# The last image's expert weights on chip and picked by number, and ten tiles of the image before placed behind its bias product

**Profiler page.** One profiled execution on the slowest core, in us unless ns is written; L12 is line 12 of the kernel. 1 busy time (PEld: TensorE's weight loads), 2 busy tenths in 40 slices (PEclk: granted clock), 3 DMA queues, 4 the chain that ended last, 5 costly groups with the idle time before them and its releaser, 6 DMA issues.

```text
span 1409.7 us, 51058 instructions
## 1 busy us (share of the span) xinstructions
PE 1061.3 (75%) x22444; PEld 845.8 (60%) x22444; DVE 814.4 (58%) x1609; ACT 786.2 (56%) x1435; POOL 674.7 (48%) x640
## 2 busy tenths in 40 slices
PE   4586868877778769988887779987878777883390
PEld 3565646565567558874576467864766555682290
DVE  5767676767658464565578364556785483433131
ACT  2766666676666536665575535665774463551060
POOL 2755555665545753456455743357457650005304
PEclk9697988998997879997898989999987899997595
DMA  7302121320002223531112125521112201546472
GB/s 160 93 23 52 63 52 62 63 68 22 23 22 59 68 72 113 165 102 42 40 27 86 44 78 158 160 70 30 37 38 83 78 18 32 143 129 193 120 205 58
DMA packets 150525, 111.11 MB, mean 79 GB/s; under 512 B 44010, under 2 KB 131875, under 8 KB 149795
## 3 DMA queue, kind: packets, MB, share of 16 engines
q1 hardware_dynamic: 146210, 99.47, 25.5%
q0 software_dynamic: 4096, 8.40, 2.0%
HBM read 84.17 MB, written 23.66 MB: 76 GB/s over the span
## 4 chain that ended last, share of the span: by engine, by line
PE 54%; ACT 16%; DVE 13%; issue 8%; SPq 3%; POOL 2%; DMA 2%; another core or an unknown queue 1%; POOLq 0%; DVEq 0%; ACTq 0%
PE ps L868 14%; PE ps L852 10%; PE ps L1100 6%; PE ps L876 5%; PE ps L1113 5%; ACT xsb L1242 5%; DVE asb L1574 4%; ACT asb L1260 2%; DVE region L1797 2%; DMA ring<-in_L_ffn_W 2%; DVE xsb L1551 2%; PE ps L825 2%; PE ps L1022 2%; DVE ysb L1565 1%; ACT xsb L1236 1%
## 5 line engine op out<-in xcount | busy, mean ns | idle before, releaser
L743 POOL TENSOR_TENSOR ysb<-ysb,rw 128x576 f32<-128x576 f32 x300 | 337.5, 1146 | 372.0 <-DVE ysb L1565 371.8
L852 PE MATMUL ps<-xsb,ysb 64*64 64x96 f32 x11008 | 345.2, 272 | 102.3 <-issue 30.4
L852 PEld LDWEIGHTS ps<-xsb,ysb 64*64 64x64 f32 x11008 | 286.5, 150 | 176.6 <-issue 104.5
L1242 ACT ACTIVATE xsb<-xsb,pick 128x576 f32<-128x576 f32 (+1 forms) x480 | 336.2, 750 | 5.2
L1574 DVE COPY asb<-ps 128x960 f32<-128x960 f32 (+1 forms) x208 | 216.0, 1045 | 130.3 <-PE ps L868 118.7
L732 POOL TENSOR_TENSOR ysb<-rw,count 128x576 f32<-128x576 f32 (+1 forms) x150 | 174.4, 1163 | 98.6 <-PE ps L852 97.9
L868 PE MATMUL ps<-asb,vd 32*32 32x258 f32 x8192 | 200.4, 392 | 17.5 <-issue 13.6
L1251 ACT ACTIVATE osp<-ps 128x258 f32<-128x258 f32 x128 | 43.0, 443 | 268.2 <-PE ps L868 268.2
L1327 ACT ACTIVATE region<-ps,b_col 128x128 f32<-128x128 f32 x368 | 105.0, 370 | 143.2 <-PE ps L1100 143.1
L868 PEld LDWEIGHTS ps<-asb,vd 32*32 32x32 f32 x8192 | 125.5, 104 | 81.7 <-issue 49.7
L1551 DVE TENSOR_TENSOR xsb<-rw,ps 128x576 f32<-128x576 f32 (+1 forms) x150 | 108.5, 723 | 77.7 <-PE ps L852 54.7
(11 more groups left out here) (260 smaller groups left out, 1175.6 us busy)
## 6 DMA issues: line engine op xcount, KB each, us to landing
ring<-in_L_ffn_W SPq DMA_DIRECT2D x154, 256.0 KB
vd<-group_values SPq DMA_DIRECT2D x128, 128.0 KB, 2.7
asb<-in_L_ffn_W SPq DMA_DIRECT2D x30, 256.0 KB
set_rows<-ring SPq DMA_DIRECT2D x4, 1376.0 KB, 6.7
rw<-set_rows SPq DMA_DIRECT2D x30, 172.0 KB
group_values<-region SPq DMA_DIRECT2D x32, 128.0 KB, 3.6
region<-sorted_rows SPq DMA_DIRECT2D x8, 512.0 KB, 4.4
expert_rows<-region SPq DMA_DIRECT2D x8, 512.0 KB
```

Source lines behind the costliest of these rows:

```text
L743: pl.tensor_tensor(ysb[:, ch % DEPTH, 0:sets, u, :], ysb[:, ch % DEPTH, 0:sets, NU - 1, :], rows_of(ig)[:, 2 + u, first:first + sets].rear ...
L852: last = pe.matmul(ps[64 * j:64 * j + 64, bank + i, NV * GRID * q:NV * GRID * (q + 1)], ysb[rows, ch % DEPTH, col, :, :].rearrange("p u y ...
L1242: act.activation(xsb[:, ch % DEPTH, 0:sets, v, :], xsb[:, ch % DEPTH, 0:sets, NV - 1, :], ACT.Relu, bias=pick[:, v:v + 1], scale=-1.0).the ...
```

**Starting point.**

| what | value |
|---|---|
| time, median of 3 (lowest to highest) | 1357.23 us (1356.03 to 1357.27) |
| span of the profiled execution | 1409.7 us |
| share of the span: PE, PEld, DVE, ACT, POOL | 75%, 60%, 58%, 56%, 48% |
| last image's attention with the late image's 23 tiles, about 1182 to 1277 us | PE busy 40.72 of 48 us, then 37.24 of 47 us |
| last bias product, 16 matmuls | 1276.24 us, 1.75 us long |
| its sorted rows on chip | 1327.81 us |
| its tiles, about 1328 to 1376 us | PE busy 46.89 of 48 us |
| VectorE's copy of one tile's result in the tail, mean | 290 ns |
| gather, addition and store behind them | 1376 to 1410 us |

**Task.**

```python
def _L1_ffn_ref(x, Wr, br, ln_g, ln_b, W1, b1, W2, b2):     # x: 4 images x 1024 tokens x 128
    logits = xt @ Wr + br                                   # 8 experts
    probs = softmax(logits)
    top_p, top_idx = top_k(probs, 2)
    weights = top_p / top_p.sum(axis=-1, keepdims=True)
    xn = layernorm(xt)
    xe = xn[None] * ln_g[:, None, :] + ln_b[:, None, :]
    h = gelu(einsum('end,edh->enh', xe, W1) + b1[:, None, :])    # W1: 8 x 128 x 512
    y = einsum('enh,ehd->end', h, W2) + b2[:, None, :]           # W2: 8 x 512 x 128
    sel = take_along_axis(y_tok, top_idx[:, :, None], axis=1)
    out = (weights[:, :, None] * sel).sum(axis=1)
```

**Patch.** The ring of the last image goes from twelve slots to four, and these lie in the convolution's buffers. As soon as the last convolution sum is done, SyncE loads all eight experts' weights (4 MB) into the memory that held eight of the twelve slots. VectorE reads the number of each tile's expert and copies its weights, 128 x 1024 values, from there to the ring: the first four in slot 57, the others behind each tile's copy. The last image's sorted rows and turned rows get buffers of their own, so their load no longer waits for the late image's store. Of the late image's 23 tiles, 13 stand in tail slots 2 to 37 and ten (13 to 22) in tail slots 43 to 54, behind the bias product; its gather and addition move back by five and two slots. The turning of the last image's rows waits for those ten tiles.

```diff
@@ -95,8 +94,11 @@
 LATE = B - 2
-LATE_TILE_SLOTS = tuple(SLOTS + 2 + 5 * i // 3 for i in range(ROWS + 1))
-LATE_PICK_SLOT, LATE_ADD_SLOT, LATE_LAST_SLOT = SLOTS + 53, SLOTS + 72, SLOTS + 82
+LATE_SPLIT = 13
+LATE_TILE_SLOTS = tuple(SLOTS + (2 + 38 * i // LATE_SPLIT if i < LATE_SPLIT else 43 + 5 * (i - LATE_SPLIT) // 4)
+                        for i in range(ROWS + 1))
+LATE_PICK_SLOT, LATE_ADD_SLOT, LATE_LAST_SLOT = SLOTS + 58, SLOTS + 74, SLOTS + 84
+TAIL_WEIGHT_SLOT = 57
 assert len(TILE_SLOTS) == ROWS + 1 and len(TURN_ROWS_SLOTS) == TURNS
@@ -117,7 +119,7 @@
 tiles_loaded_0 tiles_loaded_1 tiles_loaded_2 tiles_turned tiles_scaled
-ring_0 ring_1 ring_2 ring_3 ring_4 ring_5 ring_6 ring_7 ring_8 ring_9 ring_10 ring_11
+ring_0 ring_1 ring_2 ring_3 experts_resident tail_weights_copied
 hidden_summed hidden_ready expert_summed expert_copied expert_stored rows_picked rows_added image_stored
@@ -334,10 +336,24 @@
         rows_in = region[:, REGION - ROWS * C:REGION].rearrange("p (i c) -> p i c", i=ROWS)
-        rows_out = rows_in
         assert at[0] <= REGION - ROWS * C
-        tail_ring = asb[:, :, :, :].rearrange("p x i n -> p (x i n)")[:, 0:(TAIL_RING - RING) * 2 * HID]\
-            .rearrange("p (r w n) -> p r w n", r=TAIL_RING - RING, w=2)
+        last_rows = x_flat[:, 0:ROWS * C].rearrange("p (i c) -> p i c", i=ROWS)
+        last_xsT = x_flat[:, ROWS * C:ROWS * (C + P)].rearrange("p (i n) -> p i n", i=ROWS)
+        resident = asb[:, :, :, :].rearrange("p x i n -> p (x i n)")[:, 0:E * 2 * HID]\
+            .rearrange("p (e w n) -> p e w n", e=E, w=2)
+        tail_ring = tuple(buffer.rearrange("p (w n) -> p w n", w=2) for buffer in (
+            vd[:, 0, :, :].rearrange("p x c -> p (x c)"), vd[:, 1, :, :].rearrange("p x c -> p (x c)"),
+            osp[:, 0, :, :, :].rearrange("p i u n -> p (i u n)")[:, 0:2 * HID],
+            osp[:, 1, :, :, :].rearrange("p i u n -> p (i u n)")[:, 0:2 * HID]))
+
+        def rows_of_tile(b, i):
+            return rows_in[:, i, :] if b < B - 1 else last_rows[:, i, :]
+
+        def row_chunk(b, q):
+            return (rows_in if b < B - 1 else last_rows)[:, CHUNKS[q]:CHUNKS[q + 1], :]
+
+        def turned_rows(b, i):
+            return xsT[:, i, :] if b < B - 1 else last_xsT[:, i, :]
 
@@ -414,16 +430,13 @@
 
-            size = RING if b < B - 1 else TAIL_RING
-            r = i % size
-            woven = (B - 1) * len(range(r, ROWS, RING)) if r < RING else 0
-            return r, (b * len(range(r, ROWS, RING)) if b < B - 1 else woven) + i // size + 1
-
-        def ring_part(r, w):
-            return ring[:, r, w, :] if r < RING else tail_ring[:, r - RING, w, :]
-
-        ring_loaded = (s.ring_0, s.ring_1, s.ring_2, s.ring_3, s.ring_4, s.ring_5, s.ring_6, s.ring_7, s.ring_8,
-                       s.ring_9, s.ring_10, s.ring_11)
+            r = i % RING
+            return r, b * len(range(r, ROWS, RING)) + i // RING + 1
+
+        def ring_part(b, i, w):
+            return ring[:, i % RING, w, :] if b < B - 1 else tail_ring[i % RING][:, w, :]
+
+        ring_loaded = (s.ring_0, s.ring_1, s.ring_2, s.ring_3)
         tiles_loaded = (s.tiles_loaded_0, s.tiles_loaded_1, s.tiles_loaded_2)
@@ -563,25 +576,32 @@
                     sp.wait_ge(s.tiles_ready, b + 1)
-                if i >= (RING if b < B - 1 else TAIL_RING):
-                    sp.wait_ge(s.expert_summed, ROWS * b + i - (RING if b < B - 1 else TAIL_RING) + 1)
+                if i >= RING:
+                    sp.wait_ge(s.expert_summed, ROWS * b + i - RING + 1)
                 elif b:
                     sp.wait_ge(s.expert_summed, ROWS * b)
-                if r == RING:
-                    sp.wait_ge(s.out_summed, IMAGES_GROUPS)
                 e = sp.value_load(owner_no[0:1, b % 2, i:i + 1], min_val=0, max_val=E - 1)
-                sp.dma_start(ring_part(r, 0), t_in["L1_ffn_W1"][bass.ds(e, 1), :, :].rearrange("e d h -> d (e h)"))\
+                sp.dma_start(ring_part(b, i, 0), t_in["L1_ffn_W1"][bass.ds(e, 1), :, :].rearrange("e d h -> d (e h)"))\
                   .then_inc(ring_loaded[r], 16)
-                sp.dma_start(ring_part(r, 1).rearrange("p (j d) -> p j d", j=HJ),
+                sp.dma_start(ring_part(b, i, 1).rearrange("p (j d) -> p j d", j=HJ),
                              t_in["L1_ffn_W2"][bass.ds(e, 1), :, :].rearrange("e (j p) d -> p (e j) d", p=P))\
...
 
+            def load_experts():
+
+                sp.wait_ge(s.out_summed, IMAGES_GROUPS)
+                for e in range(E):
+                    sp.dma_start(resident[:, e, 0, :], t_in["L1_ffn_W1"][e]).then_inc(s.experts_resident, 16)
+                    sp.dma_start(resident[:, e, 1, :].rearrange("p (j d) -> p j d", j=HJ),
+                                 t_in["L1_ffn_W2"][e].rearrange("(j p) d -> p j d", p=P))\
+                      .then_inc(s.experts_resident, 16)
+
             def load_rows(b):
                 sp.wait_ge(s.rows_sorted, 16 * TOP * NT * (b + 1))
-                if b:
+                if b and b < B - 1:
                     sp.wait_ge(s.expert_stored, 16 * 3 * b)
                 for q in range(3):
-                    sp.dma_start(rows_in[:, CHUNKS[q]:CHUNKS[q + 1], :],
+                    sp.dma_start(row_chunk(b, q),
                                  sorted_dram.rearrange("(i p) c -> p i c", p=P)[:, CHUNKS[q]:CHUNKS[q + 1], :])\
@@ -590,18 +610,17 @@
                 sp.dma_start(expert_dram.rearrange("(i p) c -> p i c", p=P)[:, CHUNKS[q]:CHUNKS[q + 1], :],
-                             rows_out[:, CHUNKS[q]:CHUNKS[q + 1], :]).then_inc(s.expert_stored, 16)
+                             row_chunk(b, q)).then_inc(s.expert_stored, 16)
 
             def work(b, slot):
-                ahead = RING if b < B - 1 else TAIL_RING
-                if slot == WEIGHT_SLOT:
-                    for i in range(ahead):
+                if slot == WEIGHT_SLOT and b < B - 1:
+                    for i in range(RING):
                         load_weights(b, i)
...
                 for i in tile_of(b, slot):
-                    if i and i - 1 + ahead < ROWS:
-                        load_weights(b, i - 1 + ahead)
+                    if i and i - 1 + RING < ROWS and b < B - 1:
+                        load_weights(b, i - 1 + RING)
                     for q in range(3):
@@ -634,6 +653,7 @@
                     side(b, slot)
+            load_experts()
             for slot in range(LAST_SLOT - TAIL_FIRST + 1):
@@ -1079,30 +1099,33 @@
                 pe.wait_ge(s.b2_added, b + 1)
-                if q >= 2:
+                if q == 0 and b == B - 1:
+                    pe.wait_ge(s.hidden_ready, ROWS * b)
+                    pe.wait_ge(s.expert_copied, ROWS * b)
+                elif q >= 2:
                     pe.wait_ge(s.tiles_scaled, TURNS * b + q - 1)
                 for i in range(4 * q, min(4 * q + 4, ROWS)):
-                    last = pe.transpose(ps[:, 6 + q % 2, i % 4 * P:(i % 4 + 1) * P], rows_in[:, i, :], ident[:, :])
+                    last = pe.transpose(ps[:, 6 + q % 2, i % 4 * P:(i % 4 + 1) * P], rows_of_tile(b, i), ident[:, :])
                 last.then_inc(s.tiles_turned, 1)
...
             def hidden(b, i):
-                r, fills = ring_of(b, i)
-                pe.wait_ge(ring_loaded[r], 32 * fills)
                 if b < B - 1:
+                    r, fills = ring_of(b, i)
+                    pe.wait_ge(ring_loaded[r], 32 * fills)
                     pe.wait_ge(s.tiles_scaled, TURNS * (b + 1))
...
                 else:
+                    pe.wait_ge(s.tail_weights_copied, i + 1)
                     pe.wait_ge(s.tiles_scaled, TURNS * b + i // 4 + 1)
...
                 for j in range(HJ):
-                    last = pe.matmul(ps[:, hidden_bank(b, i), j * P:(j + 1) * P], ring_part(r, 0)[:, j * P:(j + 1) * P],
-                                     xsT[:, i, :], start=True, stop=True)
+                    last = pe.matmul(ps[:, hidden_bank(b, i), j * P:(j + 1) * P], ring_part(b, i, 0)[:, j * P:(j + 1) * P],
+                                     turned_rows(b, i), start=True, stop=True)
                 last.then_inc(s.hidden_summed, 1)
...
             def finish(b, i):
-                r, _ = ring_of(b, i)
                 pe.wait_ge(s.hidden_ready, ROWS * b + i + 1)
@@ -1111,7 +1134,7 @@
                     last = pe.matmul(ps[:, expert_bank(b, i), 0:C], hT[:, i % 2, j, :],
-                                     ring_part(r, 1)[:, j * P:(j + 1) * P], start=(j == 0), stop=(j == HJ - 1))
+                                     ring_part(b, i, 1)[:, j * P:(j + 1) * P], start=(j == 0), stop=(j == HJ - 1))
                 last.then_inc(s.expert_summed, 1)
@@ -1794,13 +1817,24 @@
                 for i in range(4 * q, min(4 * q + 4, ROWS)):
-                    last = dve.tensor_scalar(xsT[:, i, :], ps[:, 6 + q % 2, i % 4 * P:(i % 4 + 1) * P],
+                    last = dve.tensor_scalar(turned_rows(b, i), ps[:, 6 + q % 2, i % 4 * P:(i % 4 + 1) * P],
```

(19 more changed lines are left out.)

**Predicted.** The prediction took TensorE and ScalarE to bound the tail up to the last bias product, then the wait for the last image's sorted rows, then TensorE. Sum: 1357 - 22 - 5 + 4 = 1334 us, range 1317 to 1348.

**After the run.** Run time stayed within half a per cent, down by 0.43%.

The change makes the kernel slightly faster: 1353.33 us (1348.64 to 1361.53) against 1359.79 us (1353.04 to 1366.88) in 15 runs each, ratio 0.9957 with a 95% interval of 0.9938 to 0.9976. That is 6.5 us, where 23 were forecast (1357 to 1334 us). The profiled execution took 1357.0 us.

The account below looks back on a forecast made before the run.

Parts of the forecast that it names:

- The first step that failed: Stretch up to bias product: moving ten tiles out saves 20 us of TensorE's work, up to 24 of chain; 22 summed.
- The second step that failed: Stretch behind the bias product, up to the last image's sorted rows: shorter by 0 to 12 us, likeliest 5.
- The prediction's stretch: Idle stretch behind what it called the last bias product, some 48 us in the profile, to shrink to about 30 to 35.
- Two us of loss: Last image's tiles: VectorE's added weight copies, about 1.1 us per tile, stay just under TensorE's 2.0 us; 2 us for hiccups.
- two more for the resident loads: Late image's loads: 2 us added because the resident loads stand ahead of them.
- The other side: Last 23 tiles held to about 3 us each, ten late tiles to 4: about 1362 us; chance of slower 0.07.

**Why the prediction was wrong.**

The forecast was 1334 us with a range of 1317 to 1348, 23 us less than before; the time is 1353.33 us, 6.5 us less. The direction was right and the size wrong. Two terms of the sum carry the miss: the 22 us for moving ten tiles out of the stretch up to the bias product, and the 5 us that the stretch behind it was to get shorter. The main cause of the small gain is that the moved tiles left TensorE at a lower clock where they had been, and ended last where they went.

- **The first step that failed: ten tiles leave the stretch up to the bias product, "20 us of TensorE's work alone, up to 24 us of the chain".** The stretch fell only from 103.4 us to 93.1 us, by 10.3. What took most of the rest is TensorE's clock. With ten tiles fewer between the attention's steps TensorE's single waits for ScalarE and VectorE get longer (up to 4.8 us for an exponential, where it was up to 1.4 us), and what follows such a wait runs at the lower of its two levels, 1.2 instead of 2.4 GHz: the mean granted clock of the stretch falls from 0.93 to 0.82, and the bias product, unchanged, takes 3.77 us instead of 2.05. With 36 matmuls that nothing reads put into these waits the clock came to 0.96 and the stretch to 84.3 us, 8.8 us shorter, though TensorE had more to do. In numbers: with the filling TensorE was busy 68.3 us, of which 8.9 us are filling, so 59.5 us are the attention and its 13 tiles (but for the last one's second product, which comes later). Before, the work with 23 tiles took 82.9 us. So the ten tiles are indeed some 23 us of work; but in the changed kernel the 59.5 us took 70.5 us, which gives 11 us back, and the time without work grew by 2 us (from 20.6 to 22.7). The page "TensorE: Matmul & The Clock Gate" of the Trainium skill describes under "HAM oscillation — how this bites in real kernels" a kernel in which a long wait for DMA throttles the clock again, so that each next tile starts cold. Here the waits are for other engines; the 3.77 us beside 2.05 us agree.
- **The rest of the same step.** With the clock kept up the ten tiles were worth 19.1 us (103.4 to 84.3), near the 20 to 24 us of the prediction. A part of them had stood in times when TensorE would have waited for the attention anyway: beside its attention and tiles it had no work for 24.9 of 84.4 us with the filling, against 20.6 of 103.4 before.
- **The second step that failed: the stretch behind the bias product gets shorter, by 0 to 12 us, likeliest 5.** It got 4.0 us longer, 30.7 us after 26.7. The prediction was right to distrust the profile, in which the steps of 0.70 us in SyncE's queue would have promised 13 to 18 us: a second profile of the kernel before has 26.7 us in place of 44.8, and SyncE issues the 24 loads in 19 us instead of 43. But with these steps gone the stretch is too short for the ten tiles to fit in. Bringing the weights on chip alone made it 23.6 us, and the ten tiles add 7.1 us, since they end after the rows: 2.46 us per tile, 1.5 us for their weight loads, and VectorE's first four weight copies of 3.9 us, for which TensorE stood idle 1.95 us.
- **A product taken for another.** The prediction's stretch ended at 1278 us of the first profile, 49.8 us (it says some 48) ahead of the rows on chip. That is the end of the ranks' product, from which the sorting starts; the bias product ends 5.0 us later. Cut at the ranks' end in both kernels, the first stretch falls from 98.4 to 86.5 us and the second grows from 31.7 to 37.3 us: the same two terms fail.
- **The last image's tiles.** Two us of loss were taken for VectorE's copies, and two more for the resident loads that stand ahead of the late image's; the latter cost nothing (103.1 us up to the bias product with the resident loads alone, 103.4 before). In the stretch of the last tiles the time fell by 1.8 us in one execution and grew by 0.3 us in another (48.2 before, 46.4 and 48.5 after). The 48.2 and the 48.5 us both began at the low clock, the 46.4 at full clock, so the copies themselves cost some 0.3 us. The copy was priced at 1.1 us from a copy out of PSUM, 1.045 us for 960 values; it takes 0.71 us for 1024. The page "VectorE: DVE Perf Modes" of the Trainium skill says under "Mode 2×_2P" that a copy within SBUF can use both read ports even in fp32 and one out of PSUM can't; the two durations agree.
- **The other side.** That number reading and copying hold the last tiles to 3 us each didn't come: VectorE kept up, and TensorE was busy for 44.9 of 47 us there.

The ledger by traces: 10.3 us gained in the first stretch, 4.0 lost in the second, 1.8 gained in the third and 0.1 lost in the gather and store give 8.0 us, against 6.5 us timed; a second execution of the changed kernel gives 5.2 us, and a second series of timed runs a ratio of 0.997, about 4 us. Without the shift of the tiles, the resident weights alone gave a ratio of 0.9999 (0.9971 to 1.0026). Open is why the filling matmuls saved 8.8 us of that stretch in the trace and 4 to 6 us in the timed runs, with intervals that overlap. In the profiled executions what lies ahead of the tail, the same code, took 1157.1 us with the filling and 1154.1 and 1147.2 us without; whether that is chance no experiment took apart.

**What to carry to other kernels.**

Before work is moved out of a stretch in which TensorE alternates with other engines, price what stays behind at the clock that it will then get: the moved work may be what keeps the clock up. Price the place it goes to by what ends last there once the work has arrived: here ten tiles needed longer than the idle time they were to fill. Cut both kernels at the same instruction, found by what it reads and writes and not by its number of matmuls. And where a profiled execution is some per cent longer than the timed ones, take a second profile before trusting its longest stretch, and compare traces stretch by stretch.

**What the runs showed of the hardware that was not expected.**

- Work that nothing reads made a stretch shorter: 8.9 us of filling matmuls took 8.8 us off it in the trace (93.1 to 84.3 us), as the granted clock rose from 0.82 to 0.96.
- One profiled execution had SyncE's queue step in pieces of 0.70 us for 43 us, and took 1409.7 us; the second one of the same kernel, 1363.4 us, shows none of it.
- A copy of 1024 fp32 values within SBUF took 0.71 us, one of 960 values out of PSUM 1.045 us.
- GpSimd's sixteen scatters took 5.1 us to land beside the last image's weight loads, and 2.2 us where these were resident (medians). The rows' load took 7.6 us beside the late image's weight loads, and 5.8 us with these cut to almost nothing (medians of three).
